# A fused Mamba and atom-expert block: new turns for the units' work, more zeros matmuls, and another order of the two sequences' ends

## The chip, the cores and the metric

The kernel runs on the eight cores of one Trainium2 chip. Each core works on two of the sixteen sequences, and no core talks to another. The time is the device time of one launch in microseconds (us), that of the slowest core. A core has five engines with a queue each: TensorE (PE, its weight loads are PEld), VectorE (DVE), ScalarE (ACT), GpSimd (POOL) and SyncE (SP, which issues the DMAs here). An engine takes its instructions strictly in the order of the program; engines wait for each other by semaphores.

## What is computed

```python
mod = silu(c) @ wmod                            # sa, ca, ga, sb, cb, gb for each sequence
h = layernorm(x) * (1 + ca) + sa
h0 = gelu(h @ w_in.T + b_in)
for direction in (forward, backward):           # Mamba, 512 channels, 16 states each
    xi, z = split(h0 @ in_w.T)
    xi = silu(depthwise_conv(xi, 4 taps))
    dtr, B, C = split(xi @ xproj.T)
    dt = softplus(dtr @ dt_w.T + dt_b)
    state[t] = exp(dt[t] * A) * state[t-1] + dt[t] * xi[t] * B[t]
    y = (sum over states of state * C + xi * D) * silu(z)
    out_dir = y @ out_w.T
r = layernorm(out_fwd + out_bwd + h0) * ln_g + ln_b
x = x + ga * (r @ w_out.T + b_out)
h = layernorm(x) * (1 + cb) + sb
gates = softmax of the two largest of h @ gate_w.T          # 8 experts
weighted = (softmax(expert_atom_weights) @ atoms) * sigmoid(importance)
vals = gates @ weighted                                     # 2048 entries per token
x = x + gb * (h @ W.T + segment_sum(h[:, cols] * vals, rows))
```

There are 16 sequences of 256 tokens with 256 features, and everything is float32 at the borders.

## The kernel before

**Units and steps.** A core has two sequences (m = 0, 1) and two directions, so four units (un = 0 to 3, un = 2m + direction). A unit's scan is cut into 16 steps, four quarters of the 16 states by four blocks of 128 channels, so there are 64 steps s = 16 un + k. One step makes four states of 128 channels by 256 tokens, a tile of 128x1024, through all engines:

- POOL, `times_b` (L596): u times B into one of eight state buffers of `h`. It waits for `sum_done` of step s - 7, since the buffer must be free.
- ACT, `decays` (L851): four exponentials into `decay_ps`.
- DVE, `scan` (L1505), and for 36 of the 64 steps `times_c` (L1518), the product with C.
- POOL, `times_c` (L608): that product in the other 28 steps (odd ones but `BY_VECTOR`), four steps later (`POOL_LAG`).
- PE, `sum_states` (L1173): four matmuls with the identity that add the states into `y_ps`, four steps later (`SUM_LAG`).

**Everything else is placed by tables.** The next unit's front (norm, input projections, convolution, `dtr`, `bc`, `dt`, `z`), the expert weights, and the back end of sequence 0 are woven into these 64 steps. `PE_AT`, `ACT_AT`, `DVE_AT` and `POOL_AT` give for units 1, 2 and 3 the step, counted from 16 (un - 1), at which an engine does its part; entries for the norm and `w_in` count only for unit 2, and those for `x0`, `x1`, `silu` only for units 2 and 3. `EXPERT_AT` gives absolute steps, and `BACK_AT` steps counted from 32. On PE a step runs in this order: zeros matmuls, the front's work, the expert work (`entry_weights`), the back end, then the sum of step s - 4. The two banks of `work_ps` are used in turn in exactly PE's program order (`bank_uses`), and a use waits until the one two before it was read by ACT or DVE. So a small move on PE also changes who waits for whom. In unit 2, `dtr` is made on PE and copied by ACT at L803, `bc` is copied at L809, the step sizes `dt` at L822; `turn_e` (L1297) turns the expert weights, and `mix` (L1305) mixes the atoms in four parts.

**Zeros.** `keep_busy` (L1322) issues as many 128x128 matmuls of zeros into `y_ps` as `WARM_AT` holds the step's number; at steps where (s - 4) is a multiple of 16 it issues none. They add nothing to the sums.

**The ends.** After step 63, PE still sums steps 60 to 63 (loop steps 64 to 67), with `value` of sequence 0 (L1250) ahead of each. Then come, by hand, the back end of sequence 1 and what is left of sequence 0: `ffn_dense` (L1260, h @ W of a token tile t), `join` (L1187 and L1190, the two directions' output projections and h0), `ffn_out` (L1271, the segment sum as matmuls with `row_pick`), `turn_r` (L1201), `attention_out` (L1210, L1211), `logits` (L1218), `pick` (L1233) and `value` (L1250). On DVE, `gate_y` (L1536) makes the y that `join` reads, `product` (L1600) and `product_rest` (L1606) make and split the entries, and `final` (L1621, L1622) makes an output tile from `out_bank`. ACT cuts at L910 and L913, and POOL at L640.

Of the kernel before, what the change touches and what calls it, by code (L numbers as in the profile page):

```python
# [38 lines left out]
TT = T // P  # L39
# [29 lines left out]
PE_AT = dict(turn_x=(-16, -9, -11), w_in=(-6, -9, 0), x0=(-5, -3, -6), x1=(-4, -2, -6), dtr=(0, 2, 0), bc=(4, 3, 2), dt0=(4, 4, 3), dt1=(4, 4, 4), z0=(9, 8, 6), z1=(9, 9, 9))  # L69

ACT_AT = dict(norm_x=(-15, -10, -15), modulate=(-7, -10, -3), gelu=(-10, -7, -5), x0=(-15, -2, -3), x1=(-2, 0, -1), silu=(-1, 1, 0), dtr=(3, 2, 4), bc=(4, 4, 4), dt=(4, 5, 5), z0=(11, 10, 7), z1=(11, 11, 12))

DVE_AT = dict(stats_x=(-16, -14, -7), conv0=(1, -1, -3), conv1=(1, -1, -2))

POOL_AT = dict(factors_x=(-21, -9, -7), inputs=(8, 11, 12))
# [3 lines left out]
EXPERT_AT = dict(max=10, exp=12, scale=12, scaled=17, turn=18, copy=18, mix=(20, 22, 23, 23), weigh=23, part=(28, 34, 36), rest=(29, 35), turn_w=(38, 38, 39, 40), copy_w=(40, 41, 41, 42))  # L79

BACK_AT = dict(join=(10, 10), stats=(11, 12), factors=(12, 13), norm=(13, 14), turn=(10, 13), affine=(14, 15), attention=(13, 14), residual=(15, 15), factors2=(17, 17), norm2=(18, 19), turn2=(17, 18), affine2=(18, 19), cut=19, rest=19, cut2=22, rest2=21, logits=(22, 22), gates=21, gap=26, share=26, gates2=29, pick=23, copy_pick=24, turn_gate=30, copy_gate=38, value=32, product=35)
# [11 lines left out]
LAST_SILU = 49  # L93
# [7 lines left out]
WARM_AT = (13, 13, 13, 13, 18, 18, 18, 18, 29, 29, 29, 29, 36, 36, 36, 39)  # L101
# [86 lines left out]
def build(nc, x, smalls, w_in, in_w, xproj, dt_w, out_w, w_out, w_ffn, b_out, eaw, atoms, imp, idx, idx_row,  # L188
# [6 lines left out]
    with ExitStack() as ctx:  # L195
# [68 lines left out]
        dt = [sb(f"dt{d}", [P, JB, T]) for d in (FWD, BWD)]  # L264
# [16 lines left out]
        x1 = [x1_first, sb("x1_last", [P, TT, D])]  # L281
# [790 lines left out]
        def _(pe):  # L1072
# [330 lines left out]
            for t in range(TT):  # L1403
                ffn_dense(0, t)
            for t in range(TT):
                join(m, t)
            ffn_out(0, 0, 0, 8)
# [3 lines left out]
            for t in range(TT):  # L1411
                attention_out(m, t)
            ffn_out(0, 1, 0, 4)
# [25 lines left out]
        def _(dve):  # L1439
# [322 lines left out]
            weigh_gates(m)  # L1762
            for g in range(PAIRS):
                product(m, g)
                if g:
                    product_rest(m, g - 1)
                if g < TT:
                    final(0, g)
# [62 lines left out]
```

## Time and profile before

| | |
|---|---|
| time, median of 3 runs | 330.89 us (330.68 to 344.17) |
| the profiled execution's own time | 332.47 us |
| its span on the slowest core (7), first to last instruction | 330.7 us |
| spans of the other cores | 326.0 to 329.3 us |
| PE busy | 283.1 us, 86% |
| DVE busy | 270.6 us, 82% |
| POOL busy | 267.7 us, 81% |
| ACT busy | 225.4 us, 68% |

The page divides the span of core 7 into 40 slices of 8.27 us. The steps fill the span from about 35 to 263 us; before them stand the loads and the first unit's front, behind them the ends.

### The profile page before, as it was taken

How to read it: one execution, taken by the hardware profiler on the slowest of the kernel's cores; microseconds unless marked ns; L12 is line 12 of the kernel's file. 1: busy time of each engine (PE TensorE's matmuls, PEld its weight loads, DVE VectorE, ACT ScalarE, POOL GpSimd, SP SyncE). 2: the span in 40 equal slices, each digit the busy share in tenths (PEclk: the TensorE clock that was granted, in tenths of full speed). 3: DMA queues.
4: the chain of work that ended last, by engine and by line, in shares of the span. 5: the costliest groups of instructions: out<-in, count | busy, mean ns of one | idle time of the engine just before them, and what ended most of it. 6: DMA issues, size and time to landing. Idle time of an engine off the chain costs nothing.

```text
span 330.7 us, 4443 instructions; the slowest of 8 cores (326.0 to 330.7 us)
## 1 busy us (share of the span) xinstructions
PE 283.1 (86%) x1487; PEld 229.0 (69%) x1487; DVE 270.6 (82%) x330; ACT 225.4 (68%) x518; POOL 267.7 (81%) x174
## 2 busy tenths in 40 slices
PE   7899698699869599959689999487999799899895
PEld 7776436588746488847478787366888588677674
DVE  1488796989999999999979989999999577244773
ACT  5477759897787976859798658886598017445670
POOL 5690699999999989999999999999999809510263
PEclk9999959799999699999799999879999799999999
DMA  6964990404124041212404153240440000000100
GB/s 178 293 227 76 264 222 27 128 0 133 34 93 128 0 129 53 78 43 87 128 0 129 22 117 105 77 128 3 138 104 0 0 2 0 2 0 0 51 1 34
DMA packets 10194, 26.70 MB, mean 81 GB/s; under 512 B 1205, under 2 KB 3640, under 8 KB 10042
## 3 DMA queue, kind: packets, MB, share of 16 engines
q1 hardware_dynamic: 10166, 26.41, 28.6%
q8 instruction: 12, 0.20, 0.3%
q14 instruction: 12, 0.10, 0.1%
q10 hardware_dynamic: 4, 0.00, 0.0%
HBM read 25.75 MB, written 0.66 MB: 80 GB/s over the span
## 4 chain that ended last, share of the span: by engine, by line
DVE 25%; PE 19%; ACT 18%; POOL 17%; issue 11%; DMA 8%; SPq 0%; DVEq 0%; POOLq 0%; ACTq 0%
DVE decay_ps L1505 10%; POOL h L596 10%; ACT decay_ps L851 7%; DVE h L1505 6%; POOL h L608 5%; PE y_ps L1173 4%; DMA bc_all<-bc_scratch 4%; PE decay_ps L1271 3%; DMA bc_scratch<-bc_raw 3%; PE work_ps L1187 2%; DVE xi L1489 2%; DMA h<-wmod_dram 2%; DVE h L1518 2%; ACT L737 2%; ACT dt L822 1%
## 5 line engine op out<-in xcount | busy, mean ns | idle before, releaser
L596 POOL TENSOR_TENSOR h<-u,bc_all 128x1024 f32<-128x1024 f32 x63 | 147.1, 2357 | 11.7 <-DVE h L1718 10.2
L1173 PE MATMUL y_ps<-h,ident 128*128 128x256 f32 x512 | 125.6, 396 | 11.8 <-POOL h L608 8.5
L1173 PEld LDWEIGHTS y_ps<-h,ident 128*128 128x128 f32 x512 | 99.5, 200 | 28.8 <-POOL h L608 10.1
L851 ACT ACTIVATE decay_ps<-dt,neg_a 128x255 f32<-128x255 f32 x256 | 105.7, 459 | 2.7 <-DVE h L1505 2.6
L1505 DVE TENSOR_TENSOR_SCAN decay_ps<-decay_ps,h 128x1024 f32<-128x1024 f32 x36 | 82.2, 2284 | 4.9 <-ACT decay_ps L851 4.2
L608 POOL TENSOR_TENSOR h<-h,bc_all 128x1024 f32<-128x1024 f32 x28 | 66.8, 2390 | 0.0
L1505 DVE TENSOR_TENSOR_SCAN h<-decay_ps,h 128x1024 f32<-128x1024 f32 x28 | 63.8, 2280 | 3.0 <-ACT decay_ps L851 2.9
L1518 DVE TENSOR_TENSOR h<-decay_ps,bc_all 128x1024 f32<-128x1024 f32 x36 | 44.1, 1224 | 3.1 <-DMA bc_all<-bc_scratch 0.8
L640 POOL TENSOR_TENSOR h<-first_picked,h 128x512 bf16<-128x512 f32 x8 | 10.6, 1348 | 29.6 <-ACT h L913 29.6
L849 ACT ACTIVATE decay_ps<-zeros 128x4 f32<-128x4 f32 x40 | 6.9, 173 | 36.2 <-DVE h L1518 35.7
L1104 PE MATMUL work_ps<-h_t,in_w_sb 128*128 128x256 f32 x112 | 25.9, 380 | 0.6 <-ACT h_t L758 0.6
L1233 PE MATMUL work_ps<-h_part,col_pick 128*128 128x256 bf16 x192 | 23.0, 273 | 1.4 <-DVE first_picked L1600 0.9
L1104 PEld LDWEIGHTS work_ps<-h_t,in_w_sb 128*128 128x128 f32 x112 | 21.0, 190 | 3.5 <-issue 0.8
L1271 PE MATMUL decay_ps<-row_pick,h 128*128 128x256 bf16 x192 | 22.5, 273 | 0.6 <-POOL h L640 0.6
L1233 PEld LDWEIGHTS work_ps<-h_part,col_pick 128*128 128x128 bf16 x192 | 18.4, 98 | 5.7 <-DVE first_picked L1600 1.6
L1271 PEld LDWEIGHTS decay_ps<-row_pick,h 128*128 128x128 bf16 x192 | 18.6, 98 | 3.4 <-POOL h L640 1.1
L910 ACT ACTIVATE h<-first_picked 128x512 bf16<-128x512 f32 x8 | 4.9, 624 | 18.5 <-PE y_ps L1173 15.0
L549 POOL TENSOR_SCALAR row_pick<-iota_f,row_f 128x256 bf16<-128x256 f32 x16 | 14.4, 924 | 3.1 <-DVE row_f L1642 3.1
L1489 DVE SCALAR_TENSOR_TENSOR xi<-work_ps,small,xi 128x255 f32<-128x255 f32 (+2 forms) x36 | 15.4, 475 | 1.6 <-ACT xi L776 1.2
L1116 PE MATMUL work_ps<-xi,xproj_sb 128*128 128x256 f32 (+1 forms) x48 | 13.1, 421 | 2.8 <-ACT xi L786 1.9
L1187 PE MATMUL work_ps<-out_w_sb,y_t 128*128 128x256 f32 x64 | 14.6, 381 | 0.7 <-ACT z L794 0.7
L1152 PE MATMUL work_ps<-dtr_t,dt_w_sb 128*128 128x256 f32 x32 | 9.5, 429 | 5.7 <-ACT dtr_t L803 4.2
(190 smaller groups left out, 366.4 us busy)
## 6 DMA issues: line engine op xcount, KB each, us to landing
bc_all<-bc_scratch SPq DMA_DIRECT2D x32, 512.0 KB, 5.6
in_w_sb<-in_w_dram SPq DMA_DIRECT2D x4, 512.0 KB, 12.5
h<-wmod_dram SPq DMA_DIRECT2D x1, 1024.0 KB, 14.4
out_w_sb<-out_w_dram SPq DMA_DIRECT2D x1, 1024.0 KB
xproj_sb<-xproj_dram SPq DMA_DIRECT2D x1, 640.0 KB, 12.2
x_buf<-x_dram SPq DMA_DIRECT2D x2, 256.0 KB, 6.6
h<-wmod_dram SPq DMA_DIRECT2D x1, 512.0 KB, 6.6
dt_w_sb<-dt_w_dram SPq DMA_DIRECT2D x1, 512.0 KB, 12.5
```

Source lines behind the costliest of these rows:

```text
L549: last = pool.tensor_scalar(row_pick[:, c, :], iota_f[:], row_f[:, c:c + 1], None, ALU.is_equal)
L596: pool.tensor_tensor(states(s), u[d][:, j:j + 1, :].broadcast_to([P, SQ, T]), b_all[:, q % 2], ALU.mult).then_inc(w_done, 1)
L608: pool.tensor_tensor(states(s), states(s), c_all[:, q % 2], ALU.mult).then_inc(pool_p_done, 1)
L851: last = act.activation(decay_ps[:, k % 2, i, lo:hi], dt[d][:, j, lo:hi], ACT.Exp, scale=neg_a[:, d, j, SQ * q + i:SQ * q + i + 1])
L1104: last = pe.matmul(dst[:, jj, :], in_w_sb[:, d, f, o:o + P], h0_t[m][:, f, :], start=(f == 0), stop=(f == FB - 1))
L1173: last = pe.matmul(y_ps[:, j, :], ident[:], states(s)[:, i, :], start=False, stop=(q == NQ - 1 and i == SQ - 1), skip_group_check=True)
L1187: pe.matmul(dst, y_t[d][:, j, tok], out_w_sb[:, d, j, :], start=(d == 0 and j == 0), stop=False, skip_group_check=True)
L1233: last = pe.matmul(halves(f"pick{g}", m)[:, jj, :], col_pick[:, f, c * P:(c + 1) * P], h2_part[:, i, f, :], start=(f == 0 and i == 0), sto ...
L1271: last = pe.matmul(out_bank(m, t), product_part[:, i, c, t * P:(t + 1) * P], row_pick[:, c, :], start=False, stop=(c == NCH - 1 and i == S ...
L1489: last = dve.scalar_tensor_tensor(out=xi[d][:, j, here], in0=src[:, j % 2, there], scalar=col(d, CW + TAPS * j + tap), in1=xi[d][:, j, her ...
L1505: dve.tensor_tensor_scan(row if by_pool(s) else decay, decay, row, 0.0, ALU.mult, ALU.add)\
L1518: dve.tensor_tensor(states(s), decay_ps[:, k % 2], c_all[:, q % 2], ALU.mult).then_inc(dve_p_done, 1)
```

## The change

It has four parts. Tables: numbers of `PE_AT`, `ACT_AT`, `POOL_AT`, `EXPERT_AT`, `BACK_AT` and `LAST_SILU`; those that count are unit 1's `bc` and `dtr` one step earlier, unit 2's `bc` on PE one earlier and its `dtr` copy on ACT one later, unit 2's norm factors on POOL two earlier, unit 3's `x1` copy and `bc` one earlier and its `z0` on PE two earlier, `mix` and the weight turns partly one earlier, `weigh` two later, sequence 0's `turn` one later, its `logits` two earlier, and gates, picks and gate turn one later. Zeros: `WARM_AT` holds 40 numbers instead of 16 (39 are issued, before 13). PE: both `ffn_dense(0, t)` leave the place ahead of sequence 1's joins, the first to behind the joins, the second to behind `attention_out`. DVE: both `final(0, t)` come ahead of sequence 1's products; before, each stood behind one of the first two.

```diff
-PE_AT = dict(... dtr=(0, 2, 0), bc=(4, 3, 2), dt0=(4, 4, 3), dt1=(4, 4, 4), z0=(9, 8, 6), z1=(9, 9, 9))
+PE_AT = dict(... dtr=(0, 2, 0), bc=(3, 2, 1), dt0=(4, 4, 3), dt1=(4, 4, 4), z0=(9, 8, 4), z1=(9, 9, 9))
...
-WARM_AT = (13, 13, 13, 13, 18, 18, 18, 18, 29, 29, 29, 29, 36, 36, 36, 39)
+WARM_AT = (14, 15, 15, 16, 16, 16, 17, 18, 18, 18, 18, 19, 19, 19, 21, 24, 24, 24, 24, 29, 32, 32, 32, 32, 32, 34, 34, 34, 34, 34, 36, 37, 39, 45, 48, 48, 53, 53, 53, 53)
...
             for t in range(TT):
-                ffn_dense(0, t)
-            for t in range(TT):
                 join(m, t)
+            ffn_dense(0, 0)
             ffn_out(0, 0, 0, 8)
...
                 attention_out(m, t)
+            ffn_dense(0, 1)
             ffn_out(0, 1, 0, 4)
...
             weigh_gates(m)
+            for t in range(TT):
+                final(0, t)
             for g in range(PAIRS):
                 product(m, g)
                 if g:
                     product_rest(m, g - 1)
-                if g < TT:
-                    final(0, g)
```

PE around steps 18 to 20, before: L1116 128x256 is `dtr` of unit 2 and L1116 32x256 its `bc`, L1297 is `turn_e`, L1152 is `dt`, L1305 is `mix`, and each L1173 x4 is the sum of one step.

```order
L1322 MATMUL y_ps<-zeros 128x128 x4
L1116 MATMUL work_ps<-xi,xproj_sb 128x256 x4
L1297 MATMUL work_ps<-ident,eaw_sb 128x8
L1173 MATMUL y_ps<-h,ident 128x256 x4
L1116 MATMUL work_ps<-xi,xproj_sb 32x256 x4
L1173 MATMUL y_ps<-h,ident 128x256 x4
L1152 MATMUL work_ps<-dtr_t,dt_w_sb 128x256 x4
L1305 MATMUL work_ps<-eaw_t,late 128x2x8 x2
L1173 MATMUL y_ps<-h,ident 128x256 x8
```

The same place in the changed kernel.

```order
L1322 MATMUL y_ps<-zeros 128x128 x4
L1116 MATMUL work_ps<-xi,xproj_sb 128x256 x4
L1116 MATMUL work_ps<-xi,xproj_sb 32x256 x4
L1297 MATMUL work_ps<-ident,eaw_sb 128x8
L1173 MATMUL y_ps<-h,ident 128x256 x4
L1322 MATMUL y_ps<-zeros 128x128 x3
L1173 MATMUL y_ps<-h,ident 128x256 x4
L1152 MATMUL work_ps<-dtr_t,dt_w_sb 128x256 x4
L1305 MATMUL work_ps<-eaw_t,late 128x2x8 x2
```

`bc` now stands ahead of `turn_e`, so `turn_e` takes the bank that ACT frees by its copy of `dtr`; three zeros stand between the sums of steps 14 and 15.

PE behind the last sum, with the names of the section on the kernel; a piece of the difference.

```order
 L1173 MATMUL y_ps<-h,ident 128x256 x4
-L1260 MATMUL decay_ps<-w_ffn_sb,h_t 128x256 x4
 L1187 MATMUL work_ps<-out_w_sb,y_t 128x256 x8
 L1190 MATMUL work_ps<-ident,h_t 128x128 x2
 L1187 MATMUL work_ps<-out_w_sb,y_t 128x256 x8
 L1190 MATMUL work_ps<-ident,h_t 128x128 x2
+L1260 MATMUL decay_ps<-w_ffn_sb,h_t 128x256 x2
 L1271 MATMUL decay_ps<-row_pick,h 128x256 x24
```

The dense product of token tile 0 now follows the joins. That of tile 1 stands later, between L1211 and the next L1271.

DVE behind sequence 1's gates (L1586), in the changed kernel: L1621 and L1622 are `final` of sequence 0, L1600 is `product` and L1606 `product_rest` of sequence 1.

```order
L1586 CAST gates<-gate_part 128x2x3x8 x3
L1621 TENSOR_TENSOR late<-decay_ps,late 128x256
L1622 TENSOR_TENSOR late<-late 128x256
L1621 TENSOR_TENSOR late<-decay_ps,late 128x256
L1622 TENSOR_TENSOR late<-late 128x256
L1600 TENSOR_TENSOR first_picked<-work_ps,first_picked 128x512 x2
L1606 TENSOR_TENSOR first_picked<-first_picked,h 128x512
```

Before, one `product` stood behind L1586, then a pair of L1621 and L1622, then the second `product`, a `product_rest` and the second pair.

## Rows read from the trace of the kernel before

**Rows 1.** The page's slices: the clock granted to TensorE, in tenths of full speed.
```profile
PEclk9999959799999699999799999879999799999999
```

**Rows 2.** The page's group of `times_b`: xcount | busy us, mean ns | idle before, releaser.
```profile
L596 POOL TENSOR_TENSOR h<-u,bc_all 128x1024 f32<-128x1024 f32 x63 | 147.1, 2357 | 11.7 <-DVE h L1718 10.2
```

**Rows 3.** Spans of three of the eight cores, with their mean granted clock.
```profile
core 0: 329.3 us, clock 0.953
...
core 3: 329.0 us, clock 0.937
...
core 7: 330.7 us, clock 0.954
```

**Rows 4.** Timeline of POOL, core 7: start us, us, line, operation [idle before <-releaser].
```profile
116.86 9.30 POOL L596 TENSOR_TENSOR h<-u,bc_all 128x1024 f32<-128x1024 f32 x4 [1.45 <-PE y_ps L1173]
```

**Rows 5.** Timeline of PE, core 7, steps 18 to 23.
```profile
96.49 1.05 PE L1322 MATMUL y_ps<-zeros 128*128 128x128 f32 x8
97.38 1.89 PE L1116 MATMUL work_ps<-xi,xproj_sb 128*128 128x256 f32 x8
...
106.95 1.13 PE L1152 MATMUL work_ps<-dtr_t,dt_w_sb 128*128 128x256 f32 x4 [0.72 <-ACT bc_raw L809]
112.08 1.04 PE L1305 MATMUL work_ps<-eaw_t,late 128*128 128x16 f32 x4 [4.00 <-ACT dt L822]
112.95 5.50 PE L1173 MATMUL y_ps<-h,ident 128*128 128x256 f32 x16
...
121.27 1.97 PE L1173 MATMUL y_ps<-h,ident 128*128 128x256 f32 x8
```

**Rows 6.** Timeline of PE, core 1: the same place.
```profile
110.81 0.62 PE L1305 MATMUL work_ps<-eaw_t,late 128*128 128x16 f32 x4 [2.12 <-ACT dt L822]
111.28 3.70 PE L1173 MATMUL y_ps<-h,ident 128*128 128x256 f32 x16
...
117.19 1.97 PE L1173 MATMUL y_ps<-h,ident 128*128 128x256 f32 x8 [1.86 <-ACT y_ps L864]
```

**Rows 7.** Timeline of PE, core 7: sum of step 59, dense products, first join.
```profile
258.63 2.51 PE L1173 MATMUL y_ps<-h,ident 128*128 128x256 f32 x8 [2.34 <-POOL h L608]
...
270.81 1.89 PE L1260 MATMUL decay_ps<-w_ffn_sb,h_t 128*128 128x256 f32 x8
272.53 3.62 PE L1187 MATMUL work_ps<-out_w_sb,y_t 128*128 128x256 f32 x16
```

**Rows 8.** Timeline of ACT, core 7: unit 2's copy of `dtr`, the next exponentials.
```profile
100.96 0.36 ACT L803 ACTIVATE dtr_t<-work_ps 128x256 f32<-128x256 f32 x1
101.39 1.67 ACT L851 ACTIVATE decay_ps<-dt,neg_a 128x255 f32<-128x255 f32 x4
```

**Rows 9.** Timeline of PE, core 6: the sum of step 18.
```profile
116.87 3.65 PE L1173 MATMUL y_ps<-h,ident 128*128 128x256 f32 x8 [1.86 <-ACT y_ps L864]
```

**Rows 10.** Timeline of DVE, core 7: the last gated y, and a norm's statistics.
```profile
270.27 1.43 DVE L1536 TENSOR_TENSOR y_t<-y_ps,z 128x512 f32<-128x512 f32 x2
...
280.53 0.43 DVE L1450 BATCH_NORM_STATS2 r_st<-work_ps 128x6 f32<-128x256 f32 x1 [0.81 <-PE work_ps L1190]
```

**Rows 11.** Timeline of PE, core 7: segment sum ahead of a turn, and the turn.
```profile
291.14 1.49 PE L1271 MATMUL decay_ps<-row_pick,h 128*128 128x256 bf16 x12
...
293.04 0.41 PE L1201 MATMUL work_ps<-ident,late 128*128 128x128 f32 x2 [0.42 <-ACT late L870]
```

**Rows 12.** Timeline of DVE, core 7: sequence 1's first two products.
```profile
306.90 0.69 DVE L1600 TENSOR_TENSOR first_picked<-work_ps,first_picked 128x512 f32<-128x512 f32 x1 [3.41 <-PE work_ps L1250]
...
308.30 0.68 DVE L1600 TENSOR_TENSOR first_picked<-work_ps,first_picked 128x512 f32<-128x512 f32 x1
```

**Rows 13.** Timeline of PE, core 1: sum of step 59, and dense products.
```profile
256.83 1.99 PE L1173 MATMUL y_ps<-h,ident 128*128 128x256 f32 x8 [1.62 <-POOL h L608]
...
267.32 1.89 PE L1260 MATMUL decay_ps<-w_ffn_sb,h_t 128*128 128x256 f32 x8
```

More of the change, by code:

```diff
@@ L66 @@
 MOD_REP = T // (4 * N_SEQ)
[L69 to L75, printed above, removed]
+PE_AT = dict(turn_x=(-16, -9, -12), w_in=(-6, -9, 0), x0=(-5, -3, -6), x1=(-4, -2, -6), dtr=(0, 2, 0), bc=(3, 2, 1), dt0=(4, 4, 3), dt1=(4, 4, 4), z0=(9, 8, 4), z1=(9, 9, 9))
+ACT_AT = dict(norm_x=(-15, -10, -15), modulate=(-9, -10, -3), gelu=(-10, -7, -5), x0=(-15, -2, -3), x1=(-3, 0, -2), silu=(2, 1, 0), dtr=(2, 3, 4), bc=(4, 4, 4), dt=(4, 5, 5), z0=(11, 10, 7), z1=(11, 11, 12))
+DVE_AT = dict(stats_x=(-16, -14, -10), conv0=(1, -1, -3), conv1=(1, -1, -2))
+POOL_AT = dict(factors_x=(-23, -11, -8), inputs=(8, 11, 12))
 GATE_AT = (3, 5)
-EXPERT_AT = dict(max=10, exp=12, scale=12, scaled=17, turn=18, copy=18, mix=(20, 22, 23, 23), weigh=23, part=(28, 34, 36), rest=(29, 35), turn_w=(38, 38, 39, 40), copy_w=(40, 41, 41, 42))
-BACK_AT = dict(join=(10, 10), stats=(11, 12), factors=(12, 13), norm=(13, 14), turn=(10, 13), affine=(14, 15), attention=(13, 14), residual=(15, 15), factors2=(17, 17), norm2=(18, 19), turn2=(17, 18), affine2=(18, 19), cut=19, rest=19, cut2=22, rest2=21, logits=(22, 22), gates=21, gap=26, share=26, gates2=29, pick=23, copy_pick=24, turn_gate=30, copy_gate=38, value=32, product=35)
+EXPERT_AT = dict(max=10, exp=12, scale=12, scaled=17, turn=18, copy=18, mix=(20, 22, 22, 23), weigh=25, part=(28, 34, 36), rest=(29, 35), turn_w=(38, 38, 39, 39), copy_w=(39, 40, 41, 41))
+BACK_AT = dict(join=(10, 10), stats=(11, 12), factors=(12, 13), norm=(13, 14), turn=(11, 13), affine=(14, 15), attention=(13, 14), residual=(15, 15), factors2=(17, 17), norm2=(18, 19), turn2=(17, 18), affine2=(18, 19), cut=19, rest=19, cut2=23, rest2=22, logits=(20, 20), gates=22, gap=27, share=27, gates2=30, pick=24, copy_pick=25, turn_gate=31, copy_gate=39, value=32, product=33)
 BY_VECTOR = (21, 41, 45, 55)
@@ L91 @@
 FIRST_Z = 1
-LAST_SILU = 49
+LAST_SILU = 48
 POOL_LAG = 4
```

## The prediction, made before the changed kernel ran

> **What bounds the kernel now.** I read the page first, then the spans of the cores, then POOL's groups, and last the timelines of the two places where POOL or PE waits.
>
> TensorE is the busiest engine by share, but its share is an average and includes doubled times at the lower of its two clock levels: the page's slices show the granted clock falling in seven slices [rows 1]. In the steps it is POOL that sets the pace. Its `times_b` is 63 instructions of 2.357 us, and of the 11.7 us that it stands idle before them, 10.2 us are the one wait for the first step [rows 2]. What is left is 1.5 us of idle in over 220 us. So within the steps an edit can win little more than what POOL waits, and almost any edit that PE, ACT or DVE can absorb costs nothing. Behind the steps, from about 263 us on, the ends are a chain through PE, DVE, ACT and POOL, with little to hide behind.
>
> The slowest core is 7 with 330.7 us; the next are core 0 with 329.3 and core 3 with 329.0 [rows 3]. The time is the maximum of eight, so a gain that only core 7 gets ends at 1.4 us.
>
> **POOL's one stall.** On core 7 POOL waits 1.45 us before step 24 [rows 4], for PE's sum of step 16, which frees its buffer. PE had waited 4.00 us for ACT's step sizes, and then ran at the lower level: `mix` in 0.87 us (112.08 to 112.95) and two sums in 5.50 us [rows 5]. On core 1 the same wait was 2.12 us, and the same two sums took 3.70 us [rows 6]. The difference, 1.8 us, is more than POOL's stall.
>
> **The change there.** `bc` now stands ahead of `turn_e`, and ACT copies `dtr` one step later. Eight instructions of this form take 1.72 us (270.81 to 272.53, dense products) [rows 7]. So `dtr` and `bc` of unit 2 run from 97.38 [rows 5] to 100.8. `turn_e` then waits for its bank: the copy now follows the exponentials that end at 101.39 + 1.67 = 103.1, and takes 0.36, so it waits until 103.4, 2.6 us in which PE stands [rows 8]. Then the sum of step 14 (1.7), three zeros, the sum of step 15 (1.7) and the four `dt` matmuls (1.7). A zeros matmul costs (97.38 - 96.49) / 4 = 0.22 us [rows 5]. That ends at 109.2. `mix` still waits for ACT until 112.08, since neither ACT's work ahead of it nor that bank has changed, but its wait is now 2.9 us instead of 4.0, with 6 us of work right ahead of it. The single wait of 4 us is cut into two of 2.6 and 2.9.
>
> If the clock stays up through that, the sum of step 16 ends by 112.1 + 0.45 + 1.75 = 114.3, and POOL, ready at 116.86 - 1.45 = 115.4, doesn't wait. The stall then goes: -1.4 us on core 7. A zero at step 21 and a second part of `mix` at step 22 also fill the place where cores 1 and 6 waited 1.86 us for ACT. Bounds: 0 if the clock falls as before, 1.45 if it doesn't. I take the upper end for the likeliest case, since the wait is nearer to core 1's than to core 7's.
>
> At one place a rule speaks against me. Core 1 and core 6 both waited 1.86 us before the sum of step 18; on core 1 it then took 1.97 us, on core 6 3.65 [rows 6, 9]. The same wait left the clock high on one core and low on another. The Trainium skill, "TensorE: Matmul & The Clock Gate", Part 1, says that the monitor behind the clock runs freely and isn't reset by the kernel, so that the moment of a change shifts from run to run; by that rule, the trace agrees. If it decides, the slowest of eight cores still draws the stall; that is the second case below.
>
> **The other zeros.** 26 more are issued, 26 x 0.22 = 5.8 us of PE time. They cost nothing where PE waits anyway (steps 14 to 17, 32 to 34, 53). They can cost at steps 21 and 24, where PE works off a backlog: the sum of step 19 ended at 121.27 + 1.8 = 123.1 [rows 5], and POOL's step 27 began at 116.86 + 3 x 2.33 = 123.85 [rows 4], 0.75 us of slack. One zero and one more part of `mix` ahead of it are 0.22 + 0.45 = 0.7 us at the full level: just hidden. At the lower level they are double, 1.4 us, and POOL loses 0.6. `weigh` moved two steps later on DVE frees the `mix` bank later, at about 127.4, and `z1` then waits about a microsecond on PE; the sum behind it still leads POOL. The four zeros at step 53 stand where PE waited for ACT; they hold nothing up.
>
> **Moves I cost at nothing.** Unit 1's `bc` and `dtr`: PE's next work waits for ACT's later copy. Norm factors, silu of `z`, `x1`, turns of the weights, logits, gates, picks: each takes the time of one step's slack from an engine that isn't POOL, or (factors) reorders POOL's own list with the same sum. The cover is POOL's saturation; without it they would be worth a step's share each, some tenths.
>
> **The ends.** Before, PE did both dense products first: 1.72 us between last sum and join [rows 7]. DVE's gated y, which the join needs, ends at 270.27 + 1.43 = 271.70 [rows 10]. So the join moves from 272.53 to about 271.75: -0.8. This passes on: DVE stood 0.81 us for the second join's end before its statistics [rows 10], and that wait goes. One dense product, 0.86 us, now stands behind the joins, where ACT and DVE are still busy with the cuts. The other, 0.86, stands ahead of the segment sum at 291.14, and PE had only 0.42 us to spare before the turn at 293.04 [rows 11]. So of the 0.8, 0.86 - 0.42 = 0.4 is given back, and 0.4 stays.
>
> Then the finals. They need 308.30 - (306.90 + 0.69) = 0.7 us between the first two products [rows 12], and about as much between the second and third. Ahead of the first they fit into the 3.41 us for which DVE waited [rows 12]. The second product comes 0.7 us earlier, its `pick` on PE follows, and ACT's copies after it; some of this is lost at PE, whose `pick` takes longer. Bounds 0 and 0.8 (the second final can add little); I take 0.5. Ends together: -0.9 us, between -0.3 and -1.6.
>
> **The last clock fall.** On core 7, PE waited 2.34 us for POOL's product of step 59, and it took 270.81 - 258.63 = 12.18 us from there to the dense products [rows 7]. On core 1 it was 1.62 us and 267.32 - 256.83 = 10.49 [rows 13]. That is 1.7 us more. The picks move a step later, but all of them still lie ahead of that wait, so I leave it as it is.
>
> **Sum.** Core 7: 330.7 - 0.9 - 1.4 = 328.4. Core 0, where I find no such stall of POOL but the late fall of the clock, 329.3 - 0.9 = 328.4. The profiled execution took 332.47 us, 1.8 over its span, the median of the runs 330.89; I take the difference of 2.3 off the median: **328.6 us**.
>
> **Rivals.**
> 1. As above: 328.6, own range 327.9 to 329.3. Chance 0.38.
> 2. The clock falls at `mix` as before on the slowest core; only the ends gain, 330.9 - 0.9 = 330.0. For it: the two sums of step 18 [rows 6, 9]. Chance 0.28.
> 3. No change at all: also the ends' gain is eaten, by the second dense product and by products that wait for PE anyway; 330.9. Against it: both waits are in the rows. Chance 0.10.
> 4. Both falls go away: core 7 and core 0 lose another 1.7, and core 3 with 329.0 - 0.9 = 328.1 or less becomes the slowest; 327.2 to 328.3, say 327.6. For it: zeros close ahead. Against it: none stands within that wait. Chance 0.10.
> 5. Slower. PE falls to the lower level in the new 2.6 us wait at `turn_e`. Then two sums, three zeros and `dt` take twice as long, 6 us more at worst, while ACT reads `dt` only 2.9 us later. ACT's step sizes slip by up to 3 us, `mix` and the sum of step 16 with them, and POOL waits that much longer. It decides from the point where PE reaches `dt`'s end later than 112. With a fall that lasts for half of it, POOL loses some 2 us: 330.9 - 0.9 + 2 = 332.0, at worst 333. Chance 0.14.
>
> **How the numbers follow.** The range leaves out the lower part of case 4 and the upper part of case 5: 327.1 to 331.6. A change of 2%, 6.6 us, is what a measurement of this kernel can tell from no change. No case reaches it; POOL's work stays, and the ends' sum is under 2 us. For mechanisms I haven't seen I leave 0.03 on either side: faster 0.03, same 0.94, slower 0.03.
>
> **What would show it.** Right: no idle before POOL's step 24; PE's `mix` after a wait under 3 us and in 0.45 us; the join at DVE's last y plus 0.05; no wait of DVE before the second statistics; the turn on PE without idle before it; two products in a row on DVE. Wrong: POOL waits over a microsecond anywhere in steps 18 to 32; `turn_e` followed by sums of 3.5 us; the time from the first join to the end not shorter than before; or a stall that a place of a table makes elsewhere.

## The result, and the profile after

Timed in turns with the kernel before, the changed kernel took 330.35 us in the median (14 executions, 330.12 to 343.89) and the kernel before 331.72 (14 executions, 330.68 to 344.17). The ratio is **0.9959, 95% interval [0.9945, 0.9973]**: 1.4 us faster, and 330.35 lies inside the predicted range. But the forecast of 328.6 was reckoned from 330.89, the median of three executions; of the fourteen that there are now it is the third lowest. From 331.72 its gain would be 3.1 us, from 330.89 it was 2.3; measured were 1.4.

In some executions of every kernel the cores of one half of the chip, or of both, had a lower granted clock and took some 10 us longer; the ratios and all means over executions below leave these out.

The page of the changed kernel, its slowest core 6:

```profile
span 328.5 us, 4547 instructions; the slowest of 8 cores (325.3 to 328.5 us)
...
PEclk9999959899998999999999999987999999999999
...
L596 POOL TENSOR_TENSOR h<-u,bc_all 128x1024 f32<-128x1024 f32 x63 | 147.5, 2361 | 11.3 <-DVE h L1718 10.8
```

Of the seven slices below 9 in [rows 1] five are left: the 6 (the place of `mix`) is gone and an 8 stands one slice earlier, at the sum of step 14, the 7 ahead of them is an 8, the 7 in mid-span and the 7 at the last sum are gone, the 8 and 7 near two thirds remain. Against [rows 2] `times_b` waits 0.5 us beyond its first wait, not 1.5. The cores:

```profile
core 0: 325.3 us, clock 0.963
...
core 6: 328.5 us, clock 0.969
core 7: 326.0 us, clock 0.969
```

The largest span fell from 330.7 [rows 3] to 328.5 us. TensorE at the place of [rows 5], here core 6 (start us, us, line, operation [idle before <-releaser]):

```profile
97.85 3.73 PE L1116 MATMUL work_ps<-xi,xproj_sb 128*128 128x256 f32 x16
103.93 0.27 PE L1297 MATMUL work_ps<-ident,eaw_sb 8*128 8x8 f32 x1 [2.35 <-ACT dtr_t L803]
104.13 3.40 PE L1173 MATMUL y_ps<-h,ident 128*128 128x256 f32 x8
...
109.76 1.89 PE L1152 MATMUL work_ps<-dtr_t,dt_w_sb 128*128 128x256 f32 x8
112.59 0.62 PE L1305 MATMUL work_ps<-eaw_t,late 128*128 128x16 f32 x4 [0.94 <-ACT dt L822]
113.06 1.97 PE L1173 MATMUL y_ps<-h,ident 128*128 128x256 f32 x8
```

Where [rows 5] has one wait of 4.00 us, this core has two, of 2.35 and 0.94. (Before, the wait was 1.50 to 4.00 us by core.) The clock did fall in the first part (a sum in 3.40 us instead of 1.99), and the second wait is only 0.94: PE used up the time ahead of it at the lower level, where nothing waits for PE. `mix` and the sum behind it then ran at the full level, which is where POOL waits. All eight cores fit this. On four the sum of step 14 took 2.95 to 3.63 us, and they waited 0.72 to 0.94 us for `mix`, with no fall there; the other four summed in 1.99 us and waited 2.12 to 2.40 us, and on three of them the clock fell. So behind `mix` it fell on five of the eight cores before, and on three after, but on four others it fell earlier. POOL's step 24 on core 6:

```profile
121.02 4.67 POOL L596 TENSOR_TENSOR h<-u,bc_all 128x1024 f32<-128x1024 f32 x2 [0.50 <-PE y_ps L1173]
```

0.50 us instead of the 1.45 of [rows 4]. On all cores POOL's idle between its first step and 250 us came down from 0.45 to 2.04 us, 1.33 in the mean, to 0 to 1.34, 0.73 in the mean. The last sum and the ends, core 6 again:

```profile
253.72 1.89 PE L1173 MATMUL y_ps<-h,ident 128*128 128x256 f32 x8
255.45 1.47 PE L1233 MATMUL work_ps<-h_part,col_pick 128*128 128x256 bf16 x12
256.81 0.44 PE L1242 MATMUL work_ps<-ident,gates 128*128 128x128 f32 x2
258.39 1.99 PE L1173 MATMUL y_ps<-h,ident 128*128 128x256 f32 x8 [1.15 <-POOL h L608]
...
269.93 3.69 PE L1187 MATMUL work_ps<-out_w_sb,y_t 128*128 128x256 f32 x16 [0.88 <-DVE y_t L1536]
...
289.39 1.13 PE L1260 MATMUL decay_ps<-w_ffn_sb,h_t 128*128 128x256 f32 x4
290.36 1.47 PE L1271 MATMUL decay_ps<-row_pick,h 128*128 128x256 bf16 x12
291.67 0.38 PE L1201 MATMUL work_ps<-ident,late 128*128 128x128 f32 x2
```

A half pick and the gate turn (L1242) now stand between the sums of steps 58 and 59. PE's wait for POOL ahead of the sum of step 59, the *last wait* below, is 1.13 to 1.16 us on all eight cores; before it was 0.36 to 2.40, and on the two cores with 2.34 and 2.40 the clock fell behind it [rows 7]. Now it falls on none. The join starts 11.54 us behind the last sum, where before the dense products alone began at 10.49 [rows 13] and the join 1.72 later: 0.68 us earlier. The turn has no idle ahead of it, where [rows 11] had 0.42.

```profile
278.00 0.43 DVE L1450 BATCH_NORM_STATS2 r_st<-work_ps 128x6 f32<-128x256 f32 x1 [0.35 <-PE work_ps L1190]
...
278.82 2.72 DVE L1606 TENSOR_TENSOR dt<-dt,h 128x512 f32<-128x512 f32 x2
...
301.81 0.42 DVE L1621 TENSOR_TENSOR late<-decay_ps,late 128x256 f32<-128x256 f32 x1
...
305.30 1.29 DVE L1600 TENSOR_TENSOR first_picked<-work_ps,first_picked 128x512 f32<-128x512 f32 x2 [1.82 <-PE work_ps L1250]
```

In this timeline of DVE the wait ahead of the statistics is 0.35 instead of 0.81 [rows 10], both finals lie in the idle ahead of the products, and two products run in a row [rows 12].

**The span in three pieces**, each the mean over eight cores of one profiled execution:

| | before | after |
|---|---|---|
| first instruction to POOL's first step | 35.00 | 35.11 |
| from there to the sum of step 59 | 222.63 | 221.97 |
| from there to the end | 70.82 | 70.17 |

The first piece is no gain of the change, but it bears on which core is the slowest: it is 32.7 to 36.3 us by core, and in both executions the slowest core is the one that starts last (core 7 at 35.83, core 6 at 36.34). The last piece is 70.4 us on a core of before where the clock stays up and 72.1 where it falls; after, it is 70.2 everywhere.

### The profile page after: what moved, and what is told of

Its sections match the earlier page's. It is cut to its first block, busy times and chain, and to the rows that moved or that the text cites. A ratio compares the mean times of both kernels' runs of the same rounds, so it can differ in the third digit from the quotient of the medians.

```text
span 328.5 us, 4547 instructions; the slowest of 8 cores (325.3 to 328.5 us)
## 1 busy us (share of the span) xinstructions
PE 286.3 (87%) x1539; PEld 233.0 (71%) x1539; DVE 273.0 (83%) x330; ACT 225.9 (69%) x518; POOL 268.5 (82%) x174
## 4 chain that ended last, share of the span: by engine, by line
DVE 25%; PE 23%; ACT 18%; POOL 17%; issue 13%; DMA 3%; DVEq 0%; POOLq 0%; ACTq 0%
DVE decay_ps L1505 11%; POOL h L596 10%; ACT decay_ps L851 7%; DVE h L1505 6%; POOL h L608 5%; PE decay_ps L1271 4%; PE work_ps L1187 3%; PE y_ps L1173 3%; DMA bc_all<-bc_scratch 2%; DVE xi L1489 2%; ACT L737 2%; PE decay_ps L1322 2%; PE work_ps L1233 2%; DVE h L1518 2%; ACT dt L822 1%
## 5 line engine op out<-in xcount | busy, mean ns | idle before, releaser
L1173 PE MATMUL y_ps<-h,ident 128*128 128x256 f32 x512 | 124.8, 393 | 7.5 <-POOL h L608 4.8
L1173 PEld LDWEIGHTS y_ps<-h,ident 128*128 128x128 f32 x512 | 97.8, 197 | 23.3 <-POOL h L608 6.5
L640 POOL TENSOR_TENSOR h<-first_picked,h 128x512 bf16<-128x512 f32 x8 | 11.1, 1404 | 27.5 <-ACT h L913 27.5
L1271 PE MATMUL decay_ps<-row_pick,h 128*128 128x256 bf16 x192 | 22.5, 273 | 0.6 <-POOL h L640 0.6
L1271 PEld LDWEIGHTS decay_ps<-row_pick,h 128*128 128x128 bf16 x192 | 18.6, 98 | 3.4 <-POOL h L640 1.0
L1116 PE MATMUL work_ps<-xi,xproj_sb 128*128 128x256 f32 (+1 forms) x48 | 13.1, 423 | 2.5 <-ACT xi L786 1.6
L1187 PEld LDWEIGHTS work_ps<-out_w_sb,y_t 128*128 128x128 f32 x64 | 11.9, 190 | 4.0 <-ACT z L794 1.3
## 6 DMA issues: line engine op xcount, KB each, us to landing
in_w_sb<-in_w_dram SPq DMA_DIRECT2D x4, 512.0 KB, 12.2
```

Source lines behind the costliest of these rows:

```text
L1173: last = pe.matmul(y_ps[:, j, :], ident[:], states(s)[:, i, :], start=False, stop=(q == NQ - 1 and i == SQ - 1), skip_group_check=True)
L1187: pe.matmul(dst, y_t[d][:, j, tok], out_w_sb[:, d, j, :], start=(d == 0 and j == 0), stop=False, skip_group_check=True)
L1271: last = pe.matmul(out_bank(m, t), product_part[:, i, c, t * P:(t + 1) * P], row_pick[:, c, :], start=False, stop=(c == NCH - 1 and i == S ...
```

## The experiments

Two numbers are given for each: the ratio to the kernel before, with its 95% interval, which goes by the slowest core, and the **core mean**, the mean span of all eight cores over the kernel's executions less that of before on the same chip (its standard error is 0.08 to 0.20 us, the larger where only five or six executions are left). A rare fall of the clock shows in the ratio more than in the core mean. "From the last sum" means from the start of the sum of step 59.

**The zeros.** The kernel before with the new `WARM_AT`:

```diff
-WARM_AT = (13, 13, 13, 13, 18, 18, 18, 18, 29, 29, 29, 29, 36, 36, 36, 39)
+WARM_AT = (14, 15, 15, 16, 16, 16, 17, 18, 18, 18, 18, 19, 19, 19, 21, 24, 24, 24, 24, 29, 32, 32, 32, 32, 32, 34, 34, 34, 34, 34, 36, 37, 39, 45, 48, 48, 53, 53, 53, 53)
```

> The kernel before with the new WARM_AT alone. Theory (the gain of the steps comes from the clock staying up at steps 18 to 23, and the zeros do that): POOL's wait before step 24 shrinks from 1.4 us to under 0.5 on the slowest core; 0.7 us faster than before. Rival (the wait of PE before mix is what counts, and only the tables shorten it): PE still waits about 4 us before mix, its two sums take over 5 us, and the time is that of before within 0.3 us.

0.9997 [0.9985, 1.0009], core mean +0.35. The new zeros alone win nothing: the clock fell behind `mix` on all eight cores and at the last sum on three.

**All the tables**, with the old zeros and the old ends:

> The kernel before with all new tables but the old WARM_AT and the old ends. Theory (zeros keep the clock up): gains at most 0.3 us. Rival (tables cut PE's 4 us wait in two, and put the picks so that PE comes late to its last wait): 1.1 us faster than before, PE waits under 1.3 us before the sum of step 59 on all cores, and takes 10.5 us from there to the dense products.

0.9955 [0.9940, 0.9970], core mean -0.92. By the ratio this is the whole gain. The last wait is 1.17 us or less on every core and the clock stays up there.

**The ends alone**, then the changed kernel with the old ends:

> The kernel before with the new order of the two ends on PE and DVE, tables and zeros as before. From the sum of step 59 to the end both traces differ by 0.25 us where the clock is up. So 0.25 us faster than before, between 0.1 and 0.4. The prediction's own step (the join's 0.8 us pass on) wants 0.9 us.

0.9981 [0.9968, 0.9995], core mean -0.19. From the last sum to the end it took 70.17 us on the cores against 70.40 on those of before where the clock stayed up: 0.23 us, a quarter of the 0.9 forecast.

> The changed kernel with the ends in the order of before. If the parts add up: 0.25 us slower than the changed kernel, so 1.1 us faster than before. By the prediction's step it would be 0.9 us slower than the changed kernel.

0.9965 [0.9953, 0.9977], core mean -0.94: with the new zeros beside the tables the core mean is that of the tables alone (-0.92).

**The picks one step later**, and nothing else (only the entries that change are shown):

```diff
-BACK_AT: cut2=22, rest2=21, gates=21, gap=26, share=26, gates2=29, pick=23, copy_pick=24, turn_gate=30, copy_gate=38
+BACK_AT: cut2=23, rest2=22, gates=22, gap=27, share=27, gates2=30, pick=24, copy_pick=25, turn_gate=31, copy_gate=39
```

> The kernel before with only sequence 0's cuts, gates, picks and gate turn one step later, as in the new tables. Theory (most of the gain is PE's last wait, which the later picks shorten below the length at which its clock falls): PE waits under 1.3 us before the sum of step 59 on every core and needs 10.5 us from there to the dense products; 0.8 us faster than before, though POOL's stall before step 24 is as before. Rival (the gain comes from step 18 to 23): within 0.3 us of before.

0.9995 [0.9978, 1.0012], core mean -0.18. A miss: the last fall was gone on all eight cores, and the time did not follow. The slowest core of its profile shows why, TensorE and then POOL:

```profile
259.44 1.99 PE L1173 MATMUL y_ps<-h,ident 128*128 128x256 f32 x8 [1.16 <-POOL h L608]
...
269.94 1.24 PE L1260 MATMUL decay_ps<-w_ffn_sb,h_t 128*128 128x256 f32 x5
```

```profile
36.48 4.66 POOL L596 TENSOR_TENSOR h<-u,bc_all 128x1024 f32<-128x1024 f32 x2 [10.55 <-DVE h L1718]
```

10.50 us to the dense products, so no fall. But the core began its steps at 36.48 and needed 222.96 us for them, so it ends at 329.8 without any fall. Taking the fall away helps only an execution whose late core had it.

**Zeros inside the last wait**: eight at step 63, where the changed kernel has none.

```diff
-WARM_AT = (..., 36, 36, 36, 39)
+WARM_AT = (..., 36, 36, 36, 39, 63, 63, 63, 63, 63, 63, 63, 63)
```

> The kernel before with eight more zeros matmuls at step 63, which PE issues in its last wait (8 x 0.22 = 1.8 us). Theory (idle time of PE ahead of the sum of step 59 is what costs): the wait shrinks to under 0.8 us, no core takes more than 10.6 us from that sum to the dense products, 0.8 us faster than before, as with the later picks. Rival (the picks' place matters otherwise, through ACT or DVE): no gain.

1.0008 [0.9991, 1.0025], core mean +0.15. No gain either. The zeros did fill the last wait: in the profiled execution it is gone on seven cores and 0.61 us on the eighth, and every core took 10.39 to 10.49 us to the dense products. But on cores 2 and 3 the rest, from the dense products to the end, took 1.1 us longer. Their granted clock was 0.82 between 276 and 292 us, and 1.00 on the other six. Whether the added zeros bring that on is not shown; the three other kernels timed on this chip had stretches of 0.81 near 23 us.

**The finals alone** ahead of the products:

> The kernel before with only both finals of sequence 0 ahead of sequence 1's products on DVE. From the traces: 0.5 us less between the first value matmuls of sequence 1 and the end (24.2 us before on core 6), so 0.5 us faster. If the new order of the dense products were worth the 0.4 us that the prediction left it, this would be only half of what the ends' order gives; the traces say that the dense products cost 0.3 us.

0.9984 [0.9963, 1.0004], core mean -0.61. From the last sum to the end 69.85 us where the clock stayed up, against 70.40: 0.55. So the finals give more than all the ends together, and the other half of the ends' edit takes 0.3 back. (The clock fell at the last sum on three cores here, where the picks stand as before.)

**The second dense product elsewhere**: the changed kernel with

```diff
             ffn_dense(0, 0)
             ffn_out(0, 0, 0, 8)
+            ffn_dense(0, 1)
...
                 attention_out(m, t)
-            ffn_dense(0, 1)
```

> The changed kernel with the second dense product moved from behind attention_out to ahead of sequence 1's first turns, where PE waits 1.35 us for ACT. Theory (its 0.87 us are on the path behind attention_out): PE waits 0.4 us before the turn of the second norm again, 0.15 to 0.35 us faster than the changed kernel, 1.6 us faster than before. Rival (the path doesn't pass there): as the changed kernel.

0.9953 [0.9935, 0.9970], core mean -1.43. It was timed on another chip than the changed kernel; it comes again below.

**Which of the tables.** Unit 2 alone, the piece on which the forecast's largest term rested (of each table only the entry that changes is shown):

```diff
-PE_AT: bc=(4, 3, 2)
+PE_AT: bc=(4, 2, 2)
-ACT_AT: dtr=(3, 2, 4)
+ACT_AT: dtr=(3, 3, 4)
```

> The kernel before with one piece of the change: unit 2's `bc` one step earlier on TensorE and its `dtr` copied one step later on ScalarE, so that TensorE's wait of 2 to 4 us at `mix` is cut in two. The new tables without the zeros gave 0.9955, the zeros alone 0.9997, the picks one step later alone 0.9995. Theory A (this cut is what the tables win by): 0.9965 or less, some 1.2 us, and GpSimd's idle before step 24 stays under 0.8 us on all cores. Theory B (the win is the two falls of the clock together, and each alone only leaves the other to the slowest core): 0.999 to 1.001, with the late wait of over 2 us and 12.2 us to the dense products still on one to three cores, one of them the slowest.

0.9997 [0.9982, 1.0012], core mean -0.12. The two entries do nothing by themselves. Core 0, TensorE and POOL:

```profile
100.96 0.22 PE L1297 MATMUL work_ps<-ident,eaw_sb 8*128 8x8 f32 x1 [1.08 <-ACT dtr_t L803]
...
109.62 1.04 PE L1305 MATMUL work_ps<-eaw_t,late 128*128 128x16 f32 x4 [3.06 <-ACT dt L822]
110.50 6.27 PE L1173 MATMUL y_ps<-h,ident 128*128 128x256 f32 x16
```

```profile
114.41 2.36 POOL L596 TENSOR_TENSOR h<-u,bc_all 128x1024 f32<-128x1024 f32 x1 [1.92 <-PE y_ps L1173]
```

The wait is cut into 1.08 and 3.06, and the clock falls in the second part all the same: two sums in 6.27 us, and POOL waits 1.92. It fell behind `mix` on six of the eight cores. POOL's idle in the steps was 1.19 us in the mean of the cores, against 1.33 before. (The two waits are not those of the changed kernel, where other entries move PE too; only the edit is the same.)

These two entries and the later picks together:

> The kernel before with both pieces: the two entries of unit 2 and the picks one step later. Theory B (both falls must go before the slowest core gains): 0.9955, 1.4 us, as the whole of the new tables, spans of the cores within 3 us of one another. Theory A (only the cut of the wait at `mix`): the same as with unit 2 alone, to 0.1%. Theory C (the win of the tables is in other entries): 0.999 or more for both.

0.9986 [0.9972, 1.0000], core mean -0.30: what the two parts give apart (-0.12 and -0.18), and no more.

All the new tables but the later picks, cuts and gates, with the old zeros and ends:

> All new tables but the picks, cuts and gates, which stay at their old steps; old zeros, old ends. Theory B: 0.999 or more, and late waits of over 2 us with the fall of the clock back on one to three cores. Theory A and Theory C: 0.9955 to 0.997, as with all the tables, since the picks add nothing.

0.9994 [0.9981, 1.0007], core mean -0.23. PE on core 4:

```profile
252.64 1.89 PE L1173 MATMUL y_ps<-h,ident 128*128 128x256 f32 x8
257.22 3.68 PE L1173 MATMUL y_ps<-h,ident 128*128 128x256 f32 x8 [2.69 <-POOL h L608]
...
269.40 0.81 PE L1260 MATMUL decay_ps<-w_ffn_sb,h_t 128*128 128x256 f32 x3
```

Without the later picks the other tables make TensorE *earlier*, and its last wait is 2.66 to 2.70 us on all eight cores. The clock falls on five of them (11.9 to 12.2 us to the dense products) and stays up on three (10.49), and what POOL had won in the steps (0.58 us idle in the mean) is lost behind them.

The entries of the units' front work alone, without those of the expert weights, the router and the ends:

> Only the entries of the units' front work (the tables of TensorE, ScalarE, VectorE and GpSimd, and the last silu one step earlier), without those of the expert weights, the router and the ends. Theory C (the win lies in the front work of units 1 and 3, less idle of GpSimd in the steps): 0.9955 to 0.997. Theory B: 0.999 or more, as the late fall stays. If the expert weights' entries (second half of `mix` two steps earlier, sums later) carry it: 0.999 here and 0.997 with all tables less the picks.

0.9982 [0.9968, 0.9997], core mean -0.44. The entries of the units' front work alone bring POOL's idle to 0.56 us. Here the last wait was 0.36 to 2.29 us and the clock fell on two cores; the wait of 2.7 us on all eight cores of the kernel above needs the other entries too. Part of POOL's idle lies at a second place that I had not looked at. POOL of the kernel before, core 3, at the norm factors of sequence 0:

```profile
190.51 0.55 POOL L554 TENSOR_TENSOR r_rstd<-r_var,minus_half 128x1 f32<-128x1 f32 x1 [0.82 <-DVE r_var L1458]
...
194.85 0.56 POOL L554 TENSOR_TENSOR r_rstd<-r_var,minus_half 128x1 f32<-128x1 f32 x1 [1.22 <-DVE r_var L1458]
```

That is 2.04 us together, more than any wait before step 24. The same place in the next experiment, core 2, has no idle:

```profile
190.50 0.59 POOL L554 TENSOR_TENSOR r_rstd<-r_var,minus_half 128x1 f32<-128x1 f32 x1
...
193.62 0.56 POOL L554 TENSOR_TENSOR r_rstd<-r_var,minus_half 128x1 f32<-128x1 f32 x1
```

But only in these two kernels is this place nearly free of idle, 0.02 and 0.03 us in the mean of the cores. Before it was 0.35, and in the changed kernel it is still 0.26. There most of what POOL won lies around step 24: 0.89 us in the mean before, 0.47 after.

**Front work and picks together**, then all the tables, the changed kernel and the variant with the other dense product, all four on one chip:

> The front work's entries and the picks one step later, without the entries of the expert weights and logits; old zeros, old ends. Theory B (GpSimd's idle in the steps falls by the front entries, the last fall of the clock goes by the picks, and one without the other is eaten by the slowest core): the mean span of the cores 0.9 us below that of before, ratio 0.996, last wait 1.2 us or less on all cores. Rival D (the front entries alone give what there is, 0.9982 as measured on another chip): 0.998.

0.9955 [0.9938, 0.9971], core mean -0.68.

> All new tables, old zeros and ends, once more, so that it stands beside the front entries with the picks on one chip. Theory B: the same as those to 0.1%, 0.9955 to 0.9965. If the expert weights' and logits' entries matter: 0.1 to 0.2% below them.

0.9956 [0.9939, 0.9974], core mean -0.68. So the front work and the picks are the whole gain of the tables; the other entries (expert weights, and `turn`, `logits` and `product` of sequence 0) add nothing. In the core mean the two parts simply add up (-0.44 and -0.18 against -0.68). In the ratio they give 0.0018 and 0.0005 apart and 0.0045 together; with intervals of 0.0015 either way that alone would not show that the slowest core needs both. But the tables less the picks are at 0.9994, at the least 0.9981, and all of them at 0.9956, at the most 0.9974, with falls on five cores in the one and on none in the other. So beside the other tables the later picks are needed.

> The changed kernel beside the two others: 0.9955 to 0.9965. The finals give 0.5 us and the later dense product takes 0.3 us back, so 0.2 us less than the tables alone; the zeros nothing.

0.9948 [0.9931, 0.9965], core mean -1.23. The first timing holds. In the core mean it is 0.55 below the tables alone on this chip, where the ends should give 0.23; with five executions of each and a standard error near 0.15 us, the rest stays open.

> The changed kernel with the second dense product behind the first product of its group, where TensorE waits for ScalarE. 0.15 to 0.3 us less than the changed kernel on the mean of the cores, ratio 0.995 to 0.9955. If the order of the dense products doesn't matter: equal to it within 0.1 us.

0.9960 [0.9943, 0.9978], core mean -1.00. A miss: it is no faster than the changed kernel. From last sum to end its cores took 70.08 us against 70.19, so only 0.1 us was to be had there.

**The old order of the dense products** in the changed kernel:

```diff
+            for t in range(TT):
+                ffn_dense(0, t)
             for t in range(TT):
                 join(m, t)
-            ffn_dense(0, 0)
             ffn_out(0, 0, 0, 8)
...
                 attention_out(m, t)
-            ffn_dense(0, 1)
```

> The changed kernel with both dense products of the first sequence ahead of the join, as before, and nothing else taken back. If the order costs what the traces say: start of the last sum to the end 69.85 us on the cores, 0.3 us below the changed kernel's 70.2, and a ratio of 0.994 to 0.995. By the prediction's step (the join 0.8 us earlier, 0.4 us of it kept): 70.6 us, slower than the changed kernel by 0.4.

Only one of its eight executions is left (329.84 us), so it has no ratio. On cores 2 to 7 of its profiled execution it took 69.8 to 69.9 us from the last sum to the end, as expected, against 70.2.

The new tables and the finals ahead of the products, with the old order of the dense products and the old zeros:

> The new tables and the finals ahead of the products, with the old order of the dense products and the old 16 zeros. If the zeros do nothing beside the tables: the same as with the new zeros within 0.1%, last sum to end 69.85 us, last wait 1.2 us or less on all cores, clock at full level there. If the new zeros hold the clock where the tables don't: falls before step 24 on more cores, and 0.2% slower.

0.9944 [0.9918, 0.9970], core mean -1.34, median of the five executions that are left 330.1 us. By its trace these are the better ends: 69.82 to 69.86 us by core. By its time it can't be told from the changed kernel. Core 7 of it beside core 6 of the changed kernel shows what the join's earlier start costs; their last sums start at 258.26 and 258.39 us. DVE, POOL, ACT and TensorE of core 7 here (L640, L1606 and L913 are the cuts of the entries; L870 applies the norm):

```profile
278.48 0.43 DVE L1450 BATCH_NORM_STATS2 r_st<-work_ps 128x6 f32<-128x256 f32 x1 [0.81 <-PE work_ps L1190]
...
279.24 0.14 DVE L1458 TENSOR_SCALAR r_var<-r_mv 128x1 f32<-128x1 f32 x1
279.30 1.93 DVE L1606 TENSOR_TENSOR dt<-dt,h 128x512 f32<-128x512 f32 x2
```

```profile
277.80 2.27 POOL L640 TENSOR_TENSOR h<-u,h 128x512 bf16<-128x512 f32 x2
280.04 1.00 POOL L554 TENSOR_TENSOR r_rstd<-r_var,minus_half 128x1 f32<-128x1 f32 x1
```

```profile
280.66 1.23 ACT L913 ACTIVATE h<-dt 128x512 bf16<-128x512 f32 x2 [1.37 <-DVE dt L1606]
281.80 1.00 ACT L870 ACTIVATE late<-work_ps,r_off,r_rstd 128x256 f32<-128x256 f32 x2
```

```profile
290.99 0.41 PE L1201 MATMUL work_ps<-ident,late 128*128 128x128 f32 x2 [0.42 <-ACT late L870]
```

And POOL and ACT of the changed kernel, core 6 (its DVE is shown in the section on the result):

```profile
278.27 2.72 POOL L640 TENSOR_TENSOR h<-u,h 128x512 bf16<-128x512 f32 x2
280.95 1.00 POOL L554 TENSOR_TENSOR r_rstd<-r_var,minus_half 128x1 f32<-128x1 f32 x1
```

```profile
281.57 0.63 ACT L913 ACTIVATE h<-dt 128x512 bf16<-128x512 f32 x1 [0.94 <-DVE dt L1606]
282.11 1.01 ACT L870 ACTIVATE late<-work_ps,r_off,r_rstd 128x256 f32<-128x256 f32 x2
```

With the dense products first, DVE's statistics are ready at 279.38, and POOL comes to the factors at 280.04: it was POOL's list, not the join, that the factors waited for, by 0.66 us. With the join first, and reckoned from each kernel's last sum, the statistics are ready 0.6 us earlier and POOL's factors start 0.8 us later, since POOL's cuts and DVE's now lie side by side and each takes longer (POOL 2.27 to 2.72 for two, DVE 1.93 to 2.72).

The factors are not what holds the norm back, though. ACT does L870 straight behind its last cut, with no idle in either kernel, and that cut waits for DVE's second cut. DVE's two cuts begin 0.6 us earlier and end 0.2 us later, at 22.97 and 23.15 us from the last sum, and so L870 starts 0.17 us later (23.54 and 23.71, on every core alike). ACT's first copy of `h_t` (L899) starts 0.30 us later (35.76 and 36.06). So 0.13 us more is added between them, and that is the second dense product's: with it elsewhere (the variant above), L870 is still at 23.71 and L899 at 35.92.

## Why the prediction was right or wrong

In the sum 330.9 - 0.9 - 1.4 both terms failed as they were argued. The ends gave 0.23 us and not 0.9: the join's earlier start did not pass on, and the move of the dense products cost 0.3 us where 0.4 was to stay. The 1.4 us of POOL's stall was to come from cutting PE's wait at `mix` in two, and that edit alone gave 0.12; what the steps gave, 0.66 us in the mean of the cores, came with the whole of the front work's entries. And the falls at the last sum, priced as staying, went.

**The base.** 330.89 was the median of three; with eleven more it is 331.72, and the thirteen that are left of them spread over 2.3 us. Its spans say so themselves: a time that is the maximum of eight cores, each with its own start and a chance of a fall, has such a spread, and I took the whole difference of 2.3 us off one draw of it.

**"The single wait of 4 us is cut into two of 2.6 and 2.9 ... The stall then goes: -1.4 us."** The two waits came (up to 2.35 and 0.72 to 2.40 us by core), but those two entries do not make the gain: alone they gave 0.12 us, and the clock fell all the same in the second half. No wait of POOL in the changed kernel's steps is longer than 0.76 us, but its idle went down by 0.6 us in the mean of the cores and not by 1.4. The steps took 0.66 us less. This comes with the entries of the units' front work, most of which I had costed at nothing ("the cover is POOL's saturation"): in the twelve profiled executions with them, the way from POOL's first step to the last sum took 221.65 to 222.15 us in the mean of the cores, and in the eight without them 222.34 to 222.68. POOL was not saturated: it stood idle for 0.45 to 2.04 us of the steps by core. Which single entry does it is open.

**"The same wait left the clock high on one core and low on another."** This held. In the tables less the picks, waits of 2.66 to 2.70 us were followed by a fall on five cores and by none on three. In the changed kernel itself, the same wait of 2.39 us on cores 3 and 5:

```profile
111.49 0.62 PE L1305 MATMUL work_ps<-eaw_t,late 128*128 128x16 f32 x4 [2.39 <-ACT dt L822]
111.96 3.03 PE L1173 MATMUL y_ps<-h,ident 128*128 128x256 f32 x8
```

```profile
109.99 1.03 PE L1305 MATMUL work_ps<-eaw_t,late 128*128 128x16 f32 x4 [2.39 <-ACT dt L822]
110.87 3.76 PE L1173 MATMUL y_ps<-h,ident 128*128 128x256 f32 x8
```

On core 3 `mix` is still at the full level and the fall comes in the sum; on core 5 it has come as `mix` starts. By the Trainium skill, "TensorE: Matmul & The Clock Gate", Part 1, the monitor runs freely and is not reset by the kernel, so the moment of a change shifts; the trace agrees. An edit to a wait changes how often the clock falls. At the last wait, over all profiled executions here but the one with zeros in that wait, it fell behind none of 129 waits of 0.36 to 1.62 us, and behind 15 of 21 waits of 1.89 to 2.71 us. And the time of a kernel that ends with its slowest core changes only as often as the late core is the one that falls.

The fifth rival's condition came true without its price: the clock fell behind the new wait at `turn_e` on four cores (the sum of step 14 in up to 3.63 us, the sign that I had named for being wrong), and ACT's step sizes were not held up, since PE still waited 0.72 to 0.94 us for them.

**"All of them still lie ahead of that wait, so I leave it as it is."** This step failed outright. They lie ahead of it, but a half pick and the gate turn now lie behind the sum of step 58 instead of ahead of it, and the pick alone fills 1.4 us of what was idle. The wait went from up to 2.40 to 1.15, and the falls behind it, 1.68 us each, from two cores to none. I had the case (both falls go, 327.6) at one in ten; its size per core was right. The tables without the picks, with 2.66 to 2.70 us and falls on five cores, show that beside them this move is what lets the gain of the steps through.

**"This passes on."** The join came 0.68 us earlier, as forecast (0.8), and DVE's wait for it went from 0.81 to 0.35. It did not pass on. The chain behind it does not go by the statistics: POOL came to the norm factors 0.66 us after they were ready, and ACT's norm (L870) stands behind ACT's last cut, which waits for DVE's second one. Starting earlier, the cuts of DVE and POOL lay side by side; that added 0.45 us to each of two groups on POOL and 0.79 us to the two on DVE, and L870 came 0.17 us later instead of 0.8 earlier. By the Trainium skill, "SBUF — State Buffer", Who interferes with whom, a DVE instruction with two SBUF inputs contends with a GpSimd instruction that reads SBUF; the trace agrees: both slow down. The second dense product did take the idle ahead of the turn, as forecast, but of the 0.4 us that it was to cost 0.13 reached the chain. Together the move costs 0.3 us (70.17 against 69.85).

**"I take 0.5"** for the finals: measured 0.55. Right, and by the mechanism named.

**The zeros** cost nothing beside the tables (core mean -0.94 with them and -0.92 without) and gave nothing: no part of my sum, rightly. Alone they had a core mean of +0.35, which no trace here explains. `z1` waited up to 0.62 us for `weigh` on TensorE without harm, where I had taken about a microsecond.

Together, from the two profiled executions: -0.66 in the steps, -0.42 by the falls (two of eight cores, 1.68 each), -0.23 in the ends, 1.3 us in the mean of the cores; over executions the core mean was -1.23. The forecast had -1.4, 0 and -0.9 on its slowest core. The part of the falls is the least sure: the later picks alone gave 0.18 us (standard error 0.11), and over the six profiled executions with the old picks and without the new `logits` entries ten of 48 cores fell, which is 0.35. That the time came inside the range is in part luck: the two terms fell 0.7 and 1.3 us short and the base was 0.8 us too low, and about 1 us that had been put at nothing came in beside them.

## What to carry to other kernels

Where the time is the slowest of several cores, look at the same place on every core and at the spread of their starts before a gain seen on one core is booked: a fall of the clock on some cores is worth its share, not its length. When an engine gets earlier, its wait for the next one gets longer, and for TensorE that can cost more than was won; check the last wait ahead of a long serial stretch in every reordering, and move real work into it. Before a gain is passed down a chain, ask when the engine after next comes to that work in its own queue.

## What the runs showed that I had not expected

- The clock fell behind a last wait of 1.93 us in one kernel (the new zeros alone), and stayed up behind waits of 2.66 to 2.70 us on three of eight cores in another.
- A stretch at the lower level did no harm where TensorE waits anyway (the sum of step 14 in 3.40 us); it shortened the wait behind it, and the next work ran at the full level.
- VectorE's and GpSimd's elementwise work on SBUF slowed each other when side by side: two of GpSimd's 128x512 cuts 2.27 to 2.72 us, two of VectorE's 1.29 alone, 1.93 partly overlapped, 2.72 fully.
- In one execution the cores start their first step up to 3.6 us apart, which can by itself make a core the slowest, as in both profiled executions of the kernels before and after.
